# Two key blocks in one exponential against one, and the router after each query block against after all of them

### What is the reference?

```python
def ref(x, Wq, bq, Wkv, bkv, Wo, Wc, bc, W1, b1, W2, b2):     # x: 32 x 2048 x 1024, 8 heads of 128
    q = heads(x @ Wq + bq) + pe;  k, v = split(x @ Wkv + bkv);  k = k + pe   # one k and v for all heads
    scores = einsum('bhqd,bkd->bhqk', q, k) / sqrt(128)
    probs = softmax(where(causal, scores, min))
    x = layernorm(x + merge(einsum('bhqk,bkd->bhqd', probs, v)) @ Wo)
    grouped = x.reshape(b, s // 32, 32, d)                     # groups of 32 tokens
    logits = einsum('bntd,des->bntes', grouped, Wc) + bc + tie  # 32 experts x 4 sets
    perm = (logits == max(logits, axis=-3))                    # one token of the group for each
    inner = relu(einsum('bnesd,esdf->bnesf', einsum('bntd,bntes->bnesd', grouped, perm), W1) + b1)
    out = einsum('bnesf,esdf->bnesd', inner, W2) + b2
    return layernorm(x + einsum('bnesd,bntes->bntd', out, perm))
```

### What was edited?

Five things change together. The exponential covers one key block, each half of the probabilities is a tensor of its own, and TensorE's order is scores of block k+2, values of block k. The normalization of a head's result moves from VectorE to ScalarE. The scaling of the first layer norm is done on ScalarE for all 16 token tiles after the last query block. The casts, transposes and matmuls of the router's logits follow it there, with two transpose banks in turn instead of one. The cast of `x2b` ahead of the gather moves from VectorE to ScalarE. Some buffers change place, and an unused identity matrix goes.

```diff
-    x2t_stage = at("x2t", [128, 8 * 512], BF16, r2 + 20 * KB)
+    x2t_stage = at("x2t", [128, 8 * 512], BF16, r2)
...
-    pTp = at("pTp", [128, 1024], BF16, r4 + T * 2 + NT * 132 * 2)
-    pT = [pTp[:, 0:512], pTp[:, 512:1024]]
+    pT = [at(f"pT{i}", [128, 512], BF16, r4 + T * 2 + NT * 132 * 2 + i * 1024)
+          for i in range(2)]
...
+    xtile_bf = at("xtile_bf", [128, 4096], BF16, r5)
...
-    casttile = at("casttile", [128, 4096], BF16, r7)
...
-    pp_sp = nc.alloc_psum_tensor("pp_sp", [128, 1024], F32).ap()
-    pp_s = [pp_sp[:, 0:512], pp_sp[:, 512:1024]]
+    pp_s = [nc.alloc_psum_tensor(f"pp_s{i}", [128, 512], F32).ap() for i in range(2)]
     pp_pv = [nc.alloc_psum_tensor(f"pp_pv{i}", [128, 512], F32).ap() for i in range(2)]
-    pp_trf0 = nc.alloc_psum_tensor("pp_trf0", [128, 512], F32).ap()
-    pp_trf = [pp_trf0, pp_trf0]
     pp_tr = nc.alloc_psum_tensor("pp_tr", [128, 512], BF16).ap()
-    pp_tr2 = pp_tr
+    pp_tr2 = nc.alloc_psum_tensor("pp_tr2", [128, 512], BF16).ap()
...
-        def ln_tile(tt, sq):
-            wait("vector", sq)
-            wait("vector", now("sDVE"))
...
-            am = inc("vector", "sDVE", 1, lambda e, tt=tt: e.tensor_scalar(
-                x2[:, tt * 1024: tt * 1024 + 1024],
-                x2[:, tt * 1024: tt * 1024 + 1024],
-                st_r[:, tt: tt + 1], st_b[:, tt: tt + 1], ALU.mult, ALU.add))
-            ln_apply_marks[tt] = am
...
-        def emit_logits(tb, s):
...
-            for t4 in range(4):
-                tt = tb * 4 + t4
-                wait("scalar", ln_apply_marks[tt])
-                cmk = inc("scalar", "sACT", 1, lambda e, tt=tt, t4=t4: e.activation(
-                    out=casttile[:, t4 * 1024: t4 * 1024 + 1024],
-                    in_=x2[:, tt * 1024: tt * 1024 + 1024], func=AF.Copy))
-            wait("tensor", cmk)
-            cvs = {}
-            for c in range(CH):
-                gwait("tensor", ("tr", 0))
-                tvv = None
-                for t4 in range(4):
-                    tvv = inc("tensor", "sPE", 1, lambda e, c=c, t4=t4: e.transpose(
-                        pp_tr[:, t4 * 128: t4 * 128 + 128],
-                        casttile[:, t4 * 1024 + c * 128: t4 * 1024 + c * 128 + 128],
-                        c_ident))
-                wait("vector", tvv)
-                cv = inc("vector", "sDVE", 1, lambda e, c=c: e.tensor_copy(
-                    x2t_stage[:, c * 512: c * 512 + 512], pp_tr[:, :]))
-                gset(("tr", 0), cv)
...
-            def emit_exp_pair(h, kc, sv, exp_m, mask_m):
+            def emit_exp(h, kc, sv, exp_m, mask_m):
+                ping = kc % 2
                 wait("scalar", sv)
-                gwait("scalar", ("pT", 0)); gwait("scalar", ("pT", 1))
-                ev = inc("scalar", "sACT", 1, lambda e: e.activation(
-                    out=pTp[:, :], in_=pp_sp[:, :], func=AF.Exp,
+                gwait("scalar", ("pT", ping))
+                ev = inc("scalar", "sACT", 1, lambda e, ping=ping: e.activation(
+                    out=pT[ping][:, :], in_=pp_s[ping][:, :], func=AF.Exp,
                     bias=c_negC, scale=cfg.SCALE))
-                exp_m[kc] = ev; exp_m[kc + 1] = ev
-                gset(("ps", 0), ev); gset(("ps", 1), ev)
-                for k2 in (kc, kc + 1):
-                    j = k2 - 4 * qb
-                    if j >= 0:
-                        wait("vector", ev)
-                        mv = inc("vector", "sDVE", 1, lambda e, ping=k2 % 2, j=j: e.tensor_tensor(
-                            pT[ping], pT[ping],
-                            c_zl[:, (3 - j) * 128: (3 - j) * 128 + 512], ALU.mult))
-                        mask_m[k2] = mv
+                exp_m[kc] = ev
+                gset(("ps", ping), ev)
+                j = kc - 4 * qb
+                if j >= 0:
+                    wait("vector", ev)
+                    mv = inc("vector", "sDVE", 1, lambda e, ping=ping, j=j: e.tensor_tensor(
+                        pT[ping][:, :], pT[ping][:, :],
+                        c_zl[:, (3 - j) * 128: (3 - j) * 128 + 512], ALU.mult))
+                    mask_m[kc] = mv
...
-                wait("vector", rv)
-                gwait("vector", ("pTn",))
+                wait("scalar", rv)
+                gwait("scalar", ("pTn",))
                 nm = None
                 for sub in range(4):
                     bank = pp_pv[sub // 2]; colo = (sub % 2) * 129
-                    nm = inc("vector", "sDVE", 1, lambda e, bank=bank, colo=colo, sub=sub:
-                             e.tensor_scalar(pTn[:, sub * 128: sub * 128 + 128],
-                                             bank[:, colo: colo + 128],
-                                             rs[:, sub: sub + 1], None, ALU.mult))
+                    nm = inc("scalar", "sACT", 1, lambda e, bank=bank, colo=colo, sub=sub:
+                             e.activation(out=pTn[:, sub * 128: sub * 128 + 128],
+                                          in_=bank[:, colo: colo + 128],
+                                          func=AF.Identity, scale=rs[:, sub: sub + 1]))
...
             for h in range(H):
                 kcmax = (qb + 1) * 4
                 exp_m = {}; mask_m = {}
-                emit_scores(h, 0, exp_m)
-                sv = emit_scores(h, 1, exp_m)
-                emit_exp_pair(h, 0, sv, exp_m, mask_m)
+                sv = emit_scores(h, 0, exp_m)
+                emit_exp(h, 0, sv, exp_m, mask_m)
+                if kcmax > 1:
+                    sv = emit_scores(h, 1, exp_m)
+                    emit_exp(h, 1, sv, exp_m, mask_m)
                 if h > 0:
                     emit_epilogue_tensor(h - 1)
-                for kc0 in range(0, kcmax, 2):
+                for kc in range(kcmax):
+                    nxt = kc + 2
                     sv = None
-                    if kc0 + 2 < kcmax:
-                        emit_scores(h, kc0 + 2, exp_m)
-                        sv = emit_scores(h, kc0 + 3, exp_m)
-                    epi["pv_last"] = emit_pv(h, kc0, kcmax, exp_m, mask_m)
-                    epi["pv_last"] = emit_pv(h, kc0 + 1, kcmax, exp_m, mask_m)
+                    if nxt < kcmax:
+                        sv = emit_scores(h, nxt, exp_m)
+                    epi["pv_last"] = emit_pv(h, kc, kcmax, exp_m, mask_m)
                     if sv is not None:
-                        emit_exp_pair(h, kc0 + 2, sv, exp_m, mask_m)
+                        emit_exp(h, nxt, sv, exp_m, mask_m)
                 emit_epilogue_pre(h)
...
-                ln_tile(tt, sq)
-            emit_logits(qb, s)
-        ln1 = ln_apply_marks[NT - 1]
+        ln1 = emit_ln(now("sACT"))
...
+        wait("scalar", ln1)
+        wait("tensor", mk_tie)
+        if s == 0:
+            wait("vector", st_tie)
+            wait("scalar", st_wkv)
+        trb = [pp_tr, pp_tr2]
+        cast_m = {}
+        def emit_cast_full(tb):
+            gwait("scalar", ("xtbf",))
+            cm = None
+            for t4 in range(4):
+                tt = tb * 4 + t4
+                cm = inc("scalar", "sACT", 1, lambda e, tt=tt, t4=t4: e.activation(
+                    out=xtile_bf[:, t4 * 1024: t4 * 1024 + 1024],
+                    in_=x2[:, tt * 1024: tt * 1024 + 1024], func=AF.Copy))
+            cast_m[tb] = cm
+        for tb in range(NQB):
+            emit_cast_full(tb)
+            wait("tensor", cast_m[tb])
+            gwait("tensor", ("x2t",))
+            cvs = {}
+            for c in range(CH):
+                bnk = trb[c % 2]
+                gwait("tensor", ("tr", c % 2))
+                tvv = None
+                for t4 in range(4):
+                    tvv = inc("tensor", "sPE", 1, lambda e, c=c, t4=t4, bnk=bnk: e.transpose(
+                        bnk[:, t4 * 128: t4 * 128 + 128],
+                        xtile_bf[:, t4 * 1024 + c * 128: t4 * 1024 + c * 128 + 128],
+                        c_ident))
+                wait("vector", tvv)
+                cv = inc("vector", "sDVE", 1, lambda e, c=c, bnk=bnk: e.tensor_copy(
+                    x2t_stage[:, c * 512: c * 512 + 512], bnk[:, :]))
+                gset(("tr", c % 2), cv)
+                cvs[c] = cv
+            gset(("xtbf",), cvs[CH - 1])
+            gwait("tensor", ("pw", 0))
+            lgv = None
+            for c in range(CH):
+                wait("tensor", cvs[c])
+                lgv = inc("tensor", "sPE", 1, lambda e, c=c: e.matmul(
+                    pp_w[:, 0:512], w_c[:, c * 128: c * 128 + 128],
+                    x2t_stage[:, c * 512: c * 512 + 512], start=(c == 0), stop=False))
+            lgv = inc("tensor", "sPE", 1, lambda e, tb=tb: e.matmul(
+                pp_w[:, 0:512], c_ones1, c_tie[:, tb * 512: tb * 512 + 512],
+                start=False, stop=True))
+            gset(("x2t",), lgv)
+            wait("vector", lgv)
+            lev = inc("vector", "sDVE", 1, lambda e, tb=tb: e.tensor_scalar(
+                lg[:, tb * 512: tb * 512 + 512], pp_w[:, 0:512], c_bc, None, ALU.add))
```

(67 more changed lines are left out.)

### What does the profiler show before the change?

The page is one execution under the profiler, slowest core; times in us unless marked ns, Lnnn a source line. Parts: engine busy times, 40 slices in busy tenths (PEclk is TensorE's granted clock), DMA queues, the critical chain, the costliest instruction groups (busy, mean ns, idle before and its releaser), DMA issues.

```text
span 5648.9 us, 64656 instructions; the slowest of 8 cores (5617.0 to 5648.9 us)
## 1 busy us (share of the span) xinstructions
PE 2829.7 (50%) x19792; PEld 1622.2 (29%) x19792; DVE 1776.2 (31%) x5001; ACT 1462.5 (26%) x2420; POOL 18.3 (0%) x35
## 2 busy tenths in 40 slices
PE   4555554623455555463355555546326555554432
PEld 2223232411232323251122232324113223333310
DVE  2331215512343121452323212155233321125433
ACT  0223232311222323231032232322122223332213
POOL 0000000000000000000000000000000000000000
PEclk9655556655765555665575555566557555555555
DMA  4200005187310000107730000011762000002374
GB/s 77 53 15 1 15 1 114 52 170 149 93 38 16 1 15 1 68 16 151 152 95 15 15 1 15 1 68 49 157 124 86 15 15 4 12 8 75 69 156 119
DMA packets 174955, 324.92 MB, mean 58 GB/s; under 512 B 5670, under 2 KB 137126, under 8 KB 169130
## 3 DMA queue, kind: packets, MB, share of 16 engines
q1 hardware_dynamic: 26474, 164.01, 9.9%
q10 hardware_dynamic: 140224, 117.45, 9.5%
q0 software_dynamic: 7936, 39.33, 4.3%
HBM read 240.01 MB, written 120.07 MB: 64 GB/s over the span
## 4 chain that ended last, share of the span: by engine, by line
PE 42%; ACT 16%; DVE 15%; DMA 15%; issue 9%; DVEq 1%; SPq 0%; ACTq 0%; POOL 0%; POOLq 0%
ACT pTp L466 11%; PE pp_pv L491 10%; PE pp_sp L459 9%; DMA rp_scratch<-rpn 6%; DMA rpe<-rp_scratch 6%; PE pp_sp L309 4%; PE pp_sp L719 4%; PE pp_w L569 3%; DVE pTn L513 3%; PE pp_sp L773 2%; PE pp_sp L688 2%; DVE gq L699 2%; DVE x L577 1%; DVE rpn L786 1%; PE pp_tr L426 1%
## 5 line engine op out<-in xcount | busy, mean ns | idle before, releaser
L466 ACT ACTIVATE pTp<-pp_sp,c_negC 128x1024 bf16<-128x1024 f32 x640 | 713.1, 1114 | 1464.0 <-PE pp_pv L491 1153.2
L459 PE MATMUL pp_sp<-qT,kT 128*128 128x512 bf16 x1280 | 650.5, 610 | 608.3 <-ACT pTp L466 608.1
L491 PE MATMUL pp_pv<-vS,pTp 128*128 128x129 bf16 x5120 | 679.0, 313 | 241.4 <-DVE pTp L475 241.3
L491 PEld LDWEIGHTS pp_pv<-vS,pTp 128*128 128x128 bf16 x5120 | 577.0, 145 | 468.1 <-issue 438.5
L475 DVE TENSOR_TENSOR pTp<-pTp,c_zl 128x512 bf16<-128x512 bf16 x512 | 195.3, 422 | 1588.2 <-ACT pTp L466 1587.8
L773 PE MATMUL pp_sp<-w_2t,inr 32*64 32x256 bf16 x1024 | 139.9, 401 | 585.5 <-DVE rpn L786 480.7
L309 PE MATMUL pp_sp<-xT,w_q 128*128 128x512 bf16 x1024 | 229.7, 388 | 289.5 <-DMA w_kv<-cwkv 219.2
L459 PEld LDWEIGHTS pp_sp<-qT,kT 128*128 128x128 bf16 x1280 | 139.6, 114 | 779.5 <-issue 721.5
L569 PE MATMUL pp_w<-w_o,atT 128*128 128x512 bf16 x1024 | 296.6, 455 | 123.8 <-DVE x L577 109.2
L786 DVE CAST rpn<-pp_sp 128x256 bf16<-128x256 f32 x256 | 108.6, 424 | 612.6 <-DMA rpe<-rp_scratch 529.2
L786 ACT CAST rpn<-pp_sp 128x256 bf16<-128x256 f32 x256 | 95.4, 373 | 714.6 <-DMA rpe<-rp_scratch 622.5
(11 more groups left out here) (95 smaller groups left out, 2972.7 us busy)
## 6 DMA issues: line engine op xcount, KB each, us to landing
rp_scratch<-rpn SPq DMA_DIRECT2D x32, 2048.0 KB, 18.6
rpe<-rp_scratch ACTq DMA_DIRECT2D x32, 2048.0 KB, 23.4
xtile<-x SPq DMA_DIRECT2D x64, 512.0 KB, 3.9
y<-x SPq DMA_DIRECT2D x64, 512.0 KB, 5.1
w<-cw ACTq DMA_DIRECT2D x12, 2048.0 KB, 8.6
w_2t<-cw ACTq DMA_DIRECT2D x48, 512.0 KB, 14.4
xT<-xT POOLq DMA_DIRECT2D x4, 4096.0 KB, 28.8
w<-w POOLq DMA_DIRECT2D x4, 2048.0 KB, 15.7
```

The costliest lines, as they stand in the source:

```text
L459: return inc("tensor", "sPE", 1, lambda e, kc=kc, ping=ping, h=h, qb=qb: e.matmul(pp_s[ping][:, :], kT[:, kc * 128: kc * 128 + 128], qT[:, ...
L466: ev = inc("scalar", "sACT", 1, lambda e: e.activation(out=pTp[:, :], in_=pp_sp[:, :], func=AF.Exp, bias=c_negC, scale=cfg.SCALE))
L491: ping=ping, sub=sub, kc=kc, kcmax=kcmax: e.matmul(bank[:, colo: colo + 129], pT[ping][:, sub * 128: sub * 128 + 128], vS[:, kc * 132: kc ...
```

### How long did it take before?

| what | us |
|---|---|
| median of 3 runs (5644.66 to 5650.28) | 5646.5 |
| profiled execution, its own time | 5650.42 |
| its span, slowest core | 5648.9 |
| busy: TensorE matmuls, VectorE, ScalarE | 2829.7, 1776.2, 1462.5 |

### What happened to the run time?

Faster: a run takes 13.9% less time than it did.

The kernel after takes 4862.07 us (median of 8 runs, 4857.7 to 4877.81) against 5647.66 us before in the same series: ratio 0.861, 95% interval 0.860 to 0.862, 786 us less. The forecast of "faster" held, but 5020 us was 158 us too much and the time lies 18 us under the range.

A forecast was written before the change was run, and what follows sets the result against it. In attention the alternation of ScalarE and TensorE, neither engine itself, was taken to bound the kernel. The terms gave 5646 - 645 - 20 + 70 = 5051, less part of the clock's gain: 5020 us, range 4880 to 5170.

The forecast's parts named there:

- the mechanism and its size at the low clock: Attention heads: two independent rings run past each other, a round of two key blocks taking 2.0 us instead of 3.34.
- two chains that take turns: Attention heads: without overlap each pair takes 4.0 us instead of 3.34, ending near 6070 us; chance of slower 0.06.
- "even" for the moved layer norm and logits: Breaks behind query blocks: three lose about 19 us each, the last grows by about 56 us, so no net change.
- 20 us in all for the output projection: Output projection in the breaks: it loses VectorE work between its adds, 20 us gained.
- the gather: Gather: the cast behind ScalarE's second copy lengthens the 1.67 to 1.70 us period by 0.27, 256 times, 70 us lost.
- the clock in the heads: Attention heads: TensorE, about 85% busy instead of 57%, may be granted more than 0.51, perhaps another 100 us gained.
- the head's switch: Change between heads: grows from 3.95 to about 4.25 us with normalization in ScalarE's queue, 32 x 0.3 = 10 us per sequence.

### Why it came out faster, and faster than forecast

**The main cause.** The old loop let ScalarE and TensorE take turns: one exponential over two key blocks freed both score banks, and it waited until the values of both blocks had been summed. A round of two blocks took 3.34 us. With one exponential for each block and TensorE's order changed to scores of block k+2, values of block k, two chains run past each other: 2.05 us at TensorE's low clock and 1.64 at the high one. With this part alone in the kernel before it took 4915.5 us instead of 5656.6, 741 us of the 786 that the whole change brings (4862.1 against 5647.7). With everything but this part it took 5628.9, 0.4% less than before.

**Right: the mechanism and its size at the low clock.** The prediction put a round of two key blocks at 2.0 us, from an exponential of 0.6, a wait of 0.25, one score and the values in 1.07, and 0.10. It measured 2.05, the exponential being 0.69 and not 0.6 (it had been read off squares of 512 columns). The Trainium skill, page "ScalarE: Activation LUTs", section "What ACT_TABLE_LOAD costs", gives an ACTIVATE with a pointer bias about 280 ns plus 0.833 ns for each column: an estimate of 707 ns for 512 columns, worked out from that page. The trace agrees within 2%: 692 ns. The case that it named for a slower kernel, two chains that take turns and 6070 us, did not occur: the timeline shows an exponential from 1719.59 to 1720.28 while TensorE runs a score from 1719.66 and values from 1720.05.

**Wrong, and the largest part of the miss: "even" for the moved layer norm and logits.** A break is the output projection, layer norm and logits behind a query block's heads. The prediction held that the last break of a sequence grows (56 us) by what the first three lose (19 us each), and saw 20 us in all for the output projection: 20 us gained. The move alone took the kernel before from 5641.1 to 5531.1 us, 110 us less. In the second sequence the three breaks fell from 46.8, 47.5 and 47.9 us to 23.0, 23.6 and 23.5, and the last grew by 40.5 and not 56. Three things were mis-sized or left out. In the last break, casts, transposes and matmuls of the logits take 41.7 us for all four query blocks (1884.90 to 1926.60), where one query block took 17.7 before (2307.50 to 2325.15): 24 us more, and not the 36 that the 56 leave beside 20 for the scalings. A round takes 9.3 to 9.7 us (casts start at 1884.90, 1894.57, 1903.83, 1913.51): with two banks in turn eight transposes and two copies take 1.26 us (starts at 1889.15 and 1890.41), where four transposes and one copy took 1.26 before (1823.24 and 1824.50). Then the output projection gained far more than 20 us. Its matmuls in the last break before the change:

```profile
2277.19 6.07 PE L569 MATMUL pp_w<-w_o,atT 128*128 128x512 bf16 x16 [1.06 <-DVE atT L529]
...
2284.91 3.61 PE L569 MATMUL pp_w<-w_o,atT 128*128 128x512 bf16 x16 [1.66 <-DVE x L577]
...
2292.22 5.30 PE L569 MATMUL pp_w<-w_o,atT 128*128 128x512 bf16 x16 [3.70 <-DVE x L577]
```

and after it:

```profile
1838.08 5.83 PE L477 MATMUL pp_w<-w_o,atT 128*128 128x512 bf16 x16 [0.89 <-DVE atT L436]
...
1845.57 3.61 PE L477 MATMUL pp_w<-w_o,atT 128*128 128x512 bf16 x16 [1.66 <-DVE x L485]
...
1850.84 3.61 PE L477 MATMUL pp_w<-w_o,atT 128*128 128x512 bf16 x16 [1.66 <-DVE x L485]
```

Before, VectorE's queue held the small steps of the layer norm, which wait for ScalarE, ahead of the next residual add. TensorE stood idle 3.70 us and came back at the low clock: 16 matmuls in 5.30 us instead of 3.61. Without those steps the pause is 1.66 us and the clock stays up; it is 0.92 to 0.94 in the three breaks instead of 0.72 to 0.74. That VectorE work would leave, the prediction saw; it priced it at 20 us in all and did not count the clock that the pause costs. Last, it put at nothing that ScalarE changes its table of functions. The old breaks took a square root of the layer norm between two blocks of exponentials, and each time ScalarE loaded a table, 1.28 us, on the way there and back:

```profile
1836.67 1.28 ACT L466 ACT_TABLE_LOAD   x1 [13.68 <-PE pp_sp L459]
...
2287.53 1.28 ACT L383 ACT_TABLE_LOAD   x1 [1.06 <-DVE st_v L379]
```

The load at 1836.67 holds up the first exponential of a block's heads, whose scores are done; the one at 2287.53 holds up a square root that VectorE waits for ahead of its next residual add. The kernel before has 32 such loads on a core and the kernel after 8. An estimate: 24 times 1.28 is 31 us, if all of them stood in the way.

Two effects outside the breaks were not in the forecast either. The choice of tokens takes 89 us instead of 112, since its transposes got the second bank too, and the second expert stage 1175 us instead of 1130 (four sequences, median of the eight cores); both come with this move alone, and why the expert stage got longer is open.

**Too dear: the gather.** The cast of the gathered tokens on ScalarE was to lengthen the period of a token tile by 0.27 us, 70 us in all. The period went from 1.70 us (mean of three, casts from 1060.34 to 1065.43) to 1.83 (casts at 1960.83 and 1962.66), 0.13 us more, which 256 times over is 33 us; over four sequences the gather with the first expert matmuls grew from 694 to 717 us on the median core, 23 us. So some 47 us of the 70 did not come.

**Undersized: the clock in the heads.** The prediction saw that a busier TensorE might be granted more, priced it at "another 100 us" and booked only 31. The granted clock in the heads rose from 0.51 to 0.68, 0.76 and 0.82 in query blocks 1, 2 and 3. An estimate of its worth: in block 0, where the clock was 0.54, a head of two rounds took 6.8 us (starts of scores at 1379.24, 1386.03, 1392.83) and the block 57.0, 2.6 more than eight heads. At that clock block 3 would take 8 x (6.8 + 6 x 2.05) + 2.6 = 155 us and took 138.5; blocks 2 and 1 would take 123 and 90 and took 113.8 and 85.3. That is 30 us a sequence and 121 in all, near the price named and four times what was booked. It is an estimate; no run holds the clock down in the new loop. That the clock alone can be worth much was tested in the old loop: four useless matmuls behind each pair brought 5299.5 us instead of 5656.6 and a clock of 0.83 in a stretch of the heads.

**Undersized: the head's switch.** The prediction had 0.3 us more for each of the 128 switches from one head to the next, for the normalization on ScalarE. What a head of block 0 takes beside its one further round grew from 3.97 us (exponentials of two heads start at 1587.07 and 1594.38, less 3.34) to 4.75 (6.8 less 2.05), 0.78 us. The normalization is 0.35 of it, as forecast: with it on VectorE such a head takes 6.45 us, both in the kernel after with it put back and with the new attention loop alone in the kernel before. Over all heads it costs 28 us: they take 1563 us with it on ScalarE and 1535 with it put back on VectorE. The other 0.43 comes with the two chains themselves, and the prediction had put it at nothing. By these rows some 61 us more were lost at the switches than forecast, an estimate.

**The sum of the miss.** The forecast gained 626 us and 786 came. On the median core the heads gained 699 us and not 676 (645 and 31 for the clock): 23 of the miss. That is near only because two errors offset each other, some 90 us too little for the clock against some 67 too much for the rest, the switch above all. The moved layer norm and logits gained 110 and not 20: 90. The gather lost 23 and not 70: 47. That makes 160.

### What carries over to other kernels?

Two engines that hand work back and forth want two independent chains, even though the smaller instruction costs more in itself (two exponentials of 692 ns against one of 1114); and the order of issue on the other engine has to follow, since the smaller exponential with the old order gave half of the gain (376 of 741 us). Where a pause of TensorE sits next to a clock of 0.5 in the windows, price the clock along with the pause, from matmuls of the same line at either level. And where a small step such as a square root stands between blocks of another function on ScalarE, count the table loads that go with it.

### What did the runs show of the hardware?

The granted clock has two levels here, 1.2 and 2.4 GHz (0.50 and 0.99 or more in the short stretches), even where a long stretch shows 0.82. Pauses of TensorE went with it, but the length of a pause alone does not tell the level. In the old loop TensorE paused 1.46 us in every round of 3.34, and the clock of the heads was 0.51. With one exponential for each block in the old order it paused 0.60 us in every round of 2.63, and the clock stayed at 0.50 for 20 us on end. With the two chains the pauses at the low clock were 0.18 us; the clock was 0.50 from 1717 to 1722.5, in which TensorE was busy 5.12 of 5.5 us, and 0.99 from 1723 to 1731, now with pauses of 0.3 us and one of 0.73. At the next head's switch TensorE stood still from 1732.5 to 1734.15, waiting for the normalization; in this pause the clock fell, and it was 0.50 from 1734 to 1740. The Trainium skill, page "TensorE: Matmul & The Clock Gate", section "What's actually happening", has the low level as the default, which activity releases; the trace agrees: 0.50 behind these two switches of heads, and 0.99 later in the head.

Four filler matmuls of 128x512 in each round, which nothing reads, took 6.3% off the kernel before (5299.5 against 5656.6 us). They measure the clock's price and are no remedy: the kernel after needs none and is 437 us faster.
